# The end of attention joined to the output product: GpSimd rounds seven pairs of output weights, and the product's inputs get four buffers

## The chip, the cores and the metric

The kernel runs on one core of one Trainium2 chip. Its time is the device time of one execution in microseconds. A core has five engines that run at their own pace and wait for each other by semaphores: TensorE (PE, with PEld for its weight loads), VectorE (DVE), ScalarE (ACT), GpSimd (POOL) and SyncE (SP), which here only issues transfers. Transfers can be issued by SP and by GpSimd.

## The reference

A block of a transformer on 2 x 1024 tokens of width 512: latent attention with 32 heads and a gated feed-forward layer, both on the normalised input, added to it.

```python
x = L0_attn_x
xn = _layernorm(x, axis=-1)
x = x + _L0_attn_ref(xn, ...) + _L0_ffn_ref(xn, ...)
# attention, last lines
probs = jax.nn.softmax(scores, axis=-1)
out = jnp.einsum('bhst,bthd->bshd', probs, v).reshape(b, s, NH * V_DIM)
return out @ wo.T
```

In the kernel the heads' values stay in the latent space of 64, and `wkv_b`'s value part is multiplied into `wo` beforehand, so that the last product is a sum over 16 pairs of heads, of 128 rows each, with 512 columns.

## The kernel before

The program has three stages. `dense` makes the latents, the keys and the feed-forward part, which it keeps in memory. `attention` then runs 256 steps (`STEPS`), in 32 windows of eight (`WINS`, `WIN`; a window is one pair of heads of one of the two sequences). Behind them comes the output product, over 16 tiles of 128 tokens (`NT`). All order is written out by hand: each engine has its own loop, and semaphores join them.

A step treats one long and one short row tile of scores. TensorE multiplies the scores (`scores`), VectorE finds the least of each row (`least`), ScalarE takes the exponential (`exp`). Each product on TensorE is done in f16 halves: ScalarE rounds a value to its high half, VectorE subtracts that and so gets the low half (`high_long` and `low_long`, `high_short` and `low_short`). The long halves are turned by a transpose of SP's DMA queue (`turn`), the short ones by TensorE (`transposes`). Five steps later (`LAG`) TensorE multiplies them with the values (`values`), and VectorE divides (`outputs`) into a buffer that SP stores, a window at a time (`store`).

The output weights, `wo_out`, 16 pairs of 128 x 512 in f32, have to be scaled by a number (`inverse`) that is known eight steps before the end (`SCALE_AT`), and split: `out_high(p)` on ScalarE writes `woh`, `out_low(p)` on VectorE writes `wol`. Tile 0 of the product is special: its inputs are loaded by GpSimd (`load_first`), turned by TensorE in four chunks (`turn_back`), split by `back_high` and `back_low`, and summed in four blocks of twelve matmuls (`first_sums`), which stand among the last steps' `values`. `first_sums(c)` needs the weight pairs 4c to 4c + 3 and the turned chunk c. The third chunk's turn, `turn_back(2)`, stands in step 255, the fourth in step 257.

Each other tile has two units of eight pairs. A unit is loaded as f32 (`load_tile` on SP; tile 1 by GpSimd), split on ScalarE and VectorE (`unit_high`, `unit_low`) into one of four buffers, turned by a DMA transpose of SP (`turn_unit`), and multiplied by TensorE (`tile_sums`, 48 matmuls a tile). VectorE adds a tile's sum to the kept feed-forward part (`finish`), and GpSimd loads that part, adds the bias to it (`add_bias`) and stores the result. The loaded tiles have two buffers in turn: the space of the queries, `qf` for even tiles, `qh` and `ql` for odd ones.

SP's queue is one row of transfers, in which a transfer that waits holds all behind it. At the join it has the last transposes of `turn`, then `load_tile(2)`, then for each tile its two transposes and the load of the tile two further on.

GpSimd rotates the queries up to the last window, and does nothing in the last eight steps but to issue loads.

## Time and profile before

| | us |
|---|---|
| time, median of 3 runs (lowest, highest) | 1358.83 (1356.51, 1365.57) |
| time of the profiled execution | 1357.25 |
| its span, first to last instruction | 1355.1 |
| TensorE busy | 1253.7 |
| VectorE busy | 1060.2 |
| ScalarE busy | 975.6 |
| GpSimd busy | 833.2 |

The profile counts an engine as busy while an instruction runs; waits and the issue of transfers by SP don't count. Matmuls overlap one another, so TensorE's pace is read from the starts of its rows. In the order of time, a row's start and its length stand first, then engine, line, operation, what is written and read, and how many like instructions the row joins; in square brackets stands how long the engine was idle before it, and what ended that.

### The profile page before, as it was taken

How to read it: one execution, taken by the hardware profiler on the slowest of the kernel's cores; microseconds unless marked ns; L12 is line 12 of the kernel's file. 1: busy time of each engine (PE TensorE's matmuls, PEld its weight loads, DVE VectorE, ACT ScalarE, POOL GpSimd, SP SyncE). 2: the span in 40 equal slices, each digit the busy share in tenths (PEclk: the TensorE clock that was granted, in tenths of full speed). 3: DMA queues.
4: the chain of work that ended last, by engine and by line, in shares of the span. 5: the costliest groups of instructions: out<-in, count | busy, mean ns of one | idle time of the engine just before them, and what ended most of it. 6: DMA issues, size and time to landing. Idle time of an engine off the chain costs nothing.

```text
span 1355.1 us, 32829 instructions
## 1 busy us (share of the span) xinstructions
PE 1253.7 (93%) x12984; PEld 818.3 (60%) x12984; DVE 1060.2 (78%) x1646; ACT 975.6 (72%) x1715; POOL 833.2 (61%) x828
## 2 busy tenths in 40 slices
PE   4999997999999999999999999999999997789997
PEld 2555544666667667666766666676676765334443
DVE  5765525999999999999999999999999998523221
ACT  6655626888988888888888888898898988411120
POOL 0124406888878787888788877888888880121211
PEclk9999997999999999999999999999999999999999
DMA  7121015899998999899799999999898899699995
GB/s 278 37 97 63 31 63 134 142 189 166 167 184 154 190 159 185 166 168 178 151 187 179 164 179 162 174 159 184 180 158 163 156 175 200 146 220 238 247 240 110
DMA packets 560648, 221.05 MB, mean 163 GB/s; under 512 B 504752, under 2 KB 540080, under 8 KB 559600
## 3 DMA queue, kind: packets, MB, share of 16 engines
q1 hardware_dynamic: 549072, 191.42, 74.6%
q0 software_dynamic: 11424, 27.54, 8.0%
q8 instruction: 103, 1.69, 0.5%
q14 instruction: 49, 0.40, 0.1%
HBM read 52.17 MB, written 25.17 MB: 57 GB/s over the span
## 4 chain that ended last, share of the span: by engine, by line
PE 38%; DVE 22%; ACT 9%; issue 8%; DMA 4%; POOL 2%; SPq 1%; ACTq 0%; DVEq 0%; POOLq 0%
DVE shift_sb L1233 8%; DVE prob_hl_sb L1239 8%; PE proj L923 6%; DMA prob_t_sb<-prob_hl_sb 3%; ACT prob_hl_sb L1074 3%; PE score_long L937 3%; PE flip L950 3%; PE score_long L938 3%; PE score_long L939 3%; PE score_long L1016 2%; PE score_long L1018 2%; PE score_long L1017 2%; PE acc L969 2%; PE acc L971 2%; PE acc L970 2%
## 5 line engine op out<-in xcount | busy, mean ns | idle before, releaser
L1239 DVE TENSOR_TENSOR prob_hl_sb<-prob_long_sb,prob_hl_sb 128x1024 f16<-128x1024 f32 (+3 forms) x256 | 360.5, 1408 | 0.0
L1233 DVE TENSOR_REDUCE shift_sb<-score_long 128x1 f32<-128x1024 f32 (+3 forms) x256 | 260.2, 1017 | 35.0 <-PE score_long L940 34.6
L1066 ACT ACTIVATE prob_long_sb<-score_long,shift_sb 128x1024 f32<-128x1024 f32 (+3 forms) x256 | 245.5, 959 | 55.4 <-DVE shift_sb L1233 54.6
L1074 ACT ACTIVATE prob_hl_sb<-prob_long_sb 128x1024 f16<-128x1024 f32 (+3 forms) x256 | 231.2, 903 | 0.0
L1186 POOL TENSOR_TENSOR qf_res<-qf_res,cosT_res 64x512 f32<-64x512 f32 x124 | 189.5, 1528 | 8.5
L1190 POOL TENSOR_TENSOR qf_res<-qf_res,rot_res 64x512 f32<-64x512 f32 x124 | 186.0, 1500 | 9.5
L937 PE MATMUL score_long<-key_hi_res,qh_res 128*128 128x512 f16 (+3 forms) x512 | 176.7, 345 | 3.7 <-PEq L47 3.3
L971 PE MATMUL acc<-ch_res,prob_t_sb 128*128 128x65 f16 x1664 | 178.2, 193 | 0.0
L970 PE MATMUL acc<-cl_res,prob_t_sb 128*128 128x64 f16 x1664 | 178.0, 192 | 0.0
L969 PE MATMUL acc<-ch_res,prob_t_sb 128*128 128x65 f16 x1664 | 177.8, 194 | 0.0
L938 PE MATMUL score_long<-key_lo_res,qh_res 128*128 128x512 f16 (+3 forms) x512 | 174.7, 341 | 0.0
L1172 POOL TENSOR_TENSOR ql_res<-qf_res,qh_res 128x512 f16<-128x512 f32 x124 | 142.3, 1168 | 52.2 <-ACT qh_res L1086 51.9
L1165 POOL DMA_DIRECT2D rot_res<-qf_res x248 | 124.4, 507 | 78.6 <-POOLq L47 38.7
L939 PE MATMUL score_long<-key_hi_res,ql_res 128*128 128x512 f16 (+3 forms) x512 | 171.2, 341 | 0.0
L1081 ACT ACTIVATE pth_short_sb<-flip 128x128 f16<-128x128 f32 (+3 forms) x256 | 112.2, 438 | 63.5 <-PE flip L950 62.7
L971 PEld LDWEIGHTS acc<-ch_res,prob_t_sb 128*128 128x128 f16 x1664 | 153.5, 97 | 0.0
L970 PEld LDWEIGHTS acc<-cl_res,prob_t_sb 128*128 128x128 f16 x1664 | 153.1, 99 | 0.0
L969 PEld LDWEIGHTS acc<-ch_res,prob_t_sb 128*128 128x128 f16 x1664 | 152.7, 97 | 0.0
L1183 POOL TENSOR_TENSOR rot_res<-rot_res,sinT_res 128x512 f32<-128x512 f32 x62 | 108.1, 1743 | 52.4 <-DMA rot_res<-qf_res 52.3
L1066 ACT ACTIVATE prob_short_sb<-score_short,shift_sb 128x128 f32<-128x128 f32 (+3 forms) x256 | 134.9, 527 | 0.0
L1245 DVE TENSOR_TENSOR ptl_short_sb<-flip,pth_short_sb 128x128 f16<-128x128 f32 (+3 forms) x256 | 123.0, 480 | 4.2 <-ACT pth_short_sb L1081 2.3
L1233 DVE TENSOR_REDUCE shift_sb<-score_short 128x1 f32<-128x128 f32 (+3 forms) x256 | 122.6, 479 | 0.8 <-PE score_short L940 0.8
(250 smaller groups left out, 3228.2 us busy)
## 6 DMA issues: line engine op xcount, KB each, us to landing
rot_res<-qf_res POOLq DMA_DIRECT2D x256, 64.0 KB, 3.2
kept_o<-o_sb SPq DMA_DIRECT2D x32, 512.0 KB, 4.2
wo_sb<-wo SPq DMA_DIRECT2D x16, 512.0 KB, 4.4
qf_res<-kept_o SPq DMA_DIRECT2D x14, 512.0 KB, 6.6
prob_t_sb<-prob_hl_sb SPq DMA_TRANSPOSE x286, 4.5
x_sb<-x SPq DMA_DIRECT2D x4, 1024.0 KB, 7.2
y_sb<-x SPq DMA_DIRECT2D x16, 256.0 KB, 3.2
kept_y<-y_sb SPq DMA_DIRECT2D x16, 256.0 KB, 2.0
```

The costliest lines, as they stand in the source:

```text
L937: nc.tensor.matmul(out, qh[:, row, q], key_hi[:, head, at], start=True, stop=False)
L938: nc.tensor.matmul(out, qh[:, row, q], key_lo[:, head, at], start=False, stop=False)
L939: nc.tensor.matmul(out, ql[:, row, q], key_hi[:, head, at], start=False, stop=not last)
L969: nc.tensor.matmul(acc[:, at:at + KVL + 1], hi, high, start=(j == 0), stop=False)
L970: nc.tensor.matmul(acc[:, at:at + KVL], hi, low, start=False, stop=False)
L971: mm = nc.tensor.matmul(acc[:, at:at + KVL + 1], lo, high, start=False, stop=(j == i))
L1066: nc.scalar.activation(prob[kind][:, s % 2, 0:width(s, kind)], score_of(s, kind), ACT.Exp, bias=shift[:, s % (2 * WIN), kind:kind + 1], sc ...
L1074: nc.scalar.activation(prob_hl[:, s % NHL, 0:n], prob[LONG][:, s % 2, 0:n], ACT.Copy).then_inc(hi_ready, 1)
L1186: op = nc.gpsimd.tensor_tensor(qf[rows, c, h, :], qf[rows, c, h, :], cosT[rows, at], ALU.mult)
L1190: nc.gpsimd.tensor_tensor(qf[rows, c, h, :], qf[rows, c, h, :], rot[rows, c, :], ALU.add).then_inc(rot_add, 1)
L1233: nc.vector.tensor_reduce(shift[:, s % (2 * WIN), kind:kind + 1], score_of(s, kind), AX.X, ALU.min).then_inc(shift_ready[kind], 1)
L1239: nc.vector.tensor_tensor(prob_hl[:, s % NHL, n:2 * n], prob[LONG][:, s % 2, 0:n], prob_hl[:, s % NHL, 0:n], ALU.subtract).then_inc(lo_rea ...
```

## The change

- `POOL_PAIRS` = 7: the pairs 0 to 6 of the output weights are scaled and split on GpSimd (`out_pair`): it scales `wo_out` in place, copies it to f16 in `woh`, and subtracts into `wol`. `first_sums` waits for GpSimd's semaphore for these. ScalarE and VectorE keep nine pairs.
- GpSimd's own row: behind its first loads the seven pairs, with the load of tile 1's first half after the fourth, and only then the last strip of tile 0 and tile 1's second half.
- VectorE in step 256: the last long low half first, then pair 7, the short low half, then the outputs. The units of tile 1 are split among the weights, `unit_low(0)` before the outputs of step 253, `unit_low(1)` behind them; ScalarE likewise.
- The loaded tiles have four buffers: the two of before and `key_hi` and `key_lo`, which no step reads behind the last scores. Tiles 2 and 3 go there. SP loads tile 2 right behind the last `turn`, tile 3 between tile 1's two transposes, tile 4 behind them, and from then on the tile three further on.
- SP stores window 30 ahead of the transpose of step 253.

The core of the diff:

```diff
+    POOL_PAIRS = 7
...
-        even_o, odd_o = qf[:].rearrange("p c h t -> p c (h t)"), [
-            flat(a[:, 0:2, :], "p r t").bitcast(F32) for a in (qh, ql)]
+        halves = lambda a: [a[:, 0:PG * P], a[:, PG * P:]]
+        o_tiles = [halves(flat(qf[:], "p c h t")), [flat(a[:, 0:2, :], "p r t").bitcast(F32) for a in (qh, ql)],
+                   halves(flat(key_hi[:], "p k t").bitcast(F32)), halves(flat(key_lo[:], "p k t").bitcast(F32))]
...
+                if s == STEPS - 3:
+                    store(w - 1)
                 turn(s)
...
+                if i < 4:
+                    sp.wait_ge(score_mm[SHORT], STEPS)
+                    sp.wait_ge(o_out[0], 16 * (WINS // 2))
+                elif i == 4:
+                    sp.wait_ge(back_mm, CHUNKS)
+                else:
+                    sp.wait_ge(ol_ready, G * (i - 4))
...
-            sp.wait_ge(back_mm, CHUNKS)
             load_tile(2)
-            for i in range(1, NT):
+            turn_unit(0)
+            load_tile(3)
+            turn_unit(1)
+            load_tile(4)
+            for i in range(2, NT):
...
-                if i + 2 < NT:
-                    load_tile(i + 2)
+                if i + 3 < NT:
+                    load_tile(i + 3)
...
-                    pe.wait_ge(wol_ready, p + 1)
+                    if p < POOL_PAIRS:
+                        pe.wait_ge(pool_wol, p + 1)
+                    else:
+                        pe.wait_ge(wol_ready, p - POOL_PAIRS + 1)
...
-            for p in range(CP):
+            out_high(POOL_PAIRS)
+            high_short(STEPS - 1)
+            for p in range(POOL_PAIRS + 1, PAIRS // 2 + 2):
                 out_high(p)
-            high_short(STEPS - 1)
-            for p in range(CP, 3 * PAIRS // 4):
+            unit_high(0)
+            for p in range(PAIRS // 2 + 2, 3 * PAIRS // 4):
                 out_high(p)
...
+            def out_pair(p):
+                nc.gpsimd.tensor_scalar(wo_out[:, p, :], wo_out[:, p, :], inverse[:], None, ALU.mult).then_inc(pool_scaled, 1)
+                pool.wait_ge(pool_scaled, p + 1)
+                nc.gpsimd.tensor_copy(woh[:, p, :], wo_out[:, p, :]).then_inc(pool_woh, 1)
+                pool.wait_ge(pool_woh, p + 1)
+                nc.gpsimd.tensor_tensor(wol[:, p, :], wo_out[:, p, :], woh[:, p, :], ALU.subtract).then_inc(pool_wol, 1)
...
+            pool.wait_ge(wo_ready, WINS)
+            pool.wait_ge(scale_ready, 2)
+            for p in range(POOL_PAIRS):
+                if p == 4:
+                    pool.wait_ge(score_mm[SHORT], STEPS - WIN)
+                    load_first(1, 0, 0, PG, one_in[0])
+                out_pair(p)
             pool.wait_ge(o_out[0], 16 * (WINS // 2))
             load_first(0, 1, PAIRS - 1, PAIRS, last_in)
...
                 if s == STEPS:
-                    for p in range(CP):
-                        out_low(p)
+                    low_long(s - 1)
+                    out_low(POOL_PAIRS)
+                    low_short(s - 1)
                 if t >= 0 and t % 2 == 1:
                     outputs(t)
...
                 if s == STEPS:
-                    for p in range(CP, 3 * PAIRS // 4):
+                    for p in range(POOL_PAIRS + 1, 3 * PAIRS // 4):
                         out_low(p)
+                    unit_low(0)
                 if s == STEPS + 2:
                     for p in range(3 * PAIRS // 4, PAIRS):
                         out_low(p)
-                    for v in range(G):
-                        unit_low(v)
+                    unit_low(1)
```

What stands on VectorE at the end of the steps, before, from the low half of step 254 on (`wol_sb` are low halves of the output weights, `rot_res` the low half of a turned chunk, `prob_hl_sb<-qh_res` that of tile 1's first unit):

```order
L1239 TENSOR_TENSOR prob_hl_sb<-prob_long_sb,prob_hl_sb 128x768 [waits hi_ready]
L1277 SCALAR_TENSOR_TENSOR wol_sb<-wo_out,inverse_sb,woh_sb 128x512 [waits woh_ready] x4
L1259 RECIPROCAL rtot_sb<-acc 128x4 [waits pv_mm]
L1264 TENSOR_TENSOR o_sb<-acc,rtot_sb 128x4x64 [waits rtot_ready]
L1245 TENSOR_TENSOR ptl_short_sb<-flip,pth_short_sb 128x512 [waits pth_ready]
L1239 TENSOR_TENSOR prob_hl_sb<-prob_long_sb,prob_hl_sb 128x640 [waits hi_ready]
L1271 SCALAR_TENSOR_TENSOR rot_res<-proj,first_hi_sb 128x512 [waits bh_ready]
L1277 SCALAR_TENSOR_TENSOR wol_sb<-wo_out,inverse_sb,woh_sb 128x512 [waits woh_ready] x8
```

And now, from the same place (line numbers have moved by 32):

```order
L1271 TENSOR_TENSOR prob_hl_sb<-prob_long_sb,prob_hl_sb 128x768 [waits hi_ready]
L1271 TENSOR_TENSOR prob_hl_sb<-prob_long_sb,prob_hl_sb 128x640 [waits hi_ready]
L1309 SCALAR_TENSOR_TENSOR wol_sb<-wo_out,inverse_sb,woh_sb 128x512 [waits woh_ready]
L1277 TENSOR_TENSOR ptl_short_sb<-flip,pth_short_sb 128x512 [waits pth_ready]
L1291 RECIPROCAL rtot_sb<-acc 128x4 [waits pv_mm]
L1296 TENSOR_TENSOR o_sb<-acc,rtot_sb 128x4x64 [waits rtot_ready]
L1303 SCALAR_TENSOR_TENSOR rot_res<-proj,first_hi_sb 128x512 [waits bh_ready]
L1309 SCALAR_TENSOR_TENSOR wol_sb<-wo_out,inverse_sb,woh_sb 128x512 [waits woh_ready] x4
L1316 SCALAR_TENSOR_TENSOR prob_hl_sb<-qh_res,prob_hl_sb 128x1024 [waits oh_ready]
```

The last long half (128x640) has moved ahead of weights and outputs, one weight pair stands in the place of four, four in that of eight, and tile 1's first unit follows at once.

SP's queue at the join, before, from the transpose of step 254 on (`qf_res<-kept_o` is half of an even tile, `qh_res` and `ql_res` an odd one, `L874` a unit's transpose):

```order
L844 DMA_TRANSPOSE prob_t_sb<-prob_hl_sb 128x12x128 [waits pv_mm,lo_ready]
L844 DMA_TRANSPOSE prob_t_sb<-prob_hl_sb 128x10x128 [waits pv_mm,lo_ready]
L881 DMA qf_res<-kept_o 128x8x128 [waits back_mm]
L881 DMA qf_res<-kept_o 128x8x128
L874 DMA_TRANSPOSE prob_t_sb<-prob_hl_sb 128x16x128 [waits pv_mm,ol_ready] x2
L881 DMA qh_res<-kept_o 128x8x128
```

And now:

```order
L847 DMA_TRANSPOSE prob_t_sb<-prob_hl_sb 128x12x128 [waits pv_mm,lo_ready]
L847 DMA_TRANSPOSE prob_t_sb<-prob_hl_sb 128x10x128 [waits pv_mm,lo_ready]
L893 DMA key_hi_res<-kept_o 128x8x128 [waits o_out0,score_short]
L893 DMA key_hi_res<-kept_o 128x8x128
L879 DMA_TRANSPOSE prob_t_sb<-prob_hl_sb 128x16x128 [waits pv_mm,ol_ready]
L893 DMA key_lo_res<-kept_o 128x8x128 [waits o_out0,score_short]
L893 DMA key_lo_res<-kept_o 128x8x128
L879 DMA_TRANSPOSE prob_t_sb<-prob_hl_sb 128x16x128 [waits pv_mm,ol_ready]
L893 DMA qf_res<-kept_o 128x8x128 [waits back_mm]
```

Tile 2 goes to the key's space and no longer waits for the last turned chunk (`back_mm`), and each of tile 1's transposes has two more loads ahead of it.

GpSimd's row now, behind its first loads (of the pairs the first stands here):

```order
L1239 DMA wqk_sb<-b 128x512
L1227 ISA
L1227 TENSOR_SCALAR wo_out<-wo_out,inverse_sb 128x512 [waits scale_ready,wo_ready]
L1229 CAST woh_sb<-wo_out 128x512 [waits pool_scaled]
L1231 TENSOR_TENSOR wol_sb<-wo_out,woh_sb 128x512 [waits pool_woh]
```

Behind the bias load, where the load of the last strip stood, an instruction that reloads GpSimd's library and the pairs have come in.

## Rows read from the trace of the kernel before

**Rows 1.** Busy by stretch: length, us busy (instructions) of PE, PEld, DVE, ACT, POOL; PEclk, DMA, GB/s
```profile
1092.00:1120.20 28.20, 25.14 (x342) 17.62 (x341) 27.02 (x43) 24.75 (x45) 23.68 (x22) 1.00 0.91 162
1120.20:1149.30 29.10, 24.67 (x333) 17.96 (x331) 25.23 (x45) 23.74 (x38) 0.54 (x1) 0.94 1.03 199
...
1179.40:1216.80 37.40, 33.26 (x144) 14.27 (x145) 7.13 (x7) 6.35 (x6) 7.34 (x8) 0.95 1.10 223
1216.80:1347.50 130.70, 126.01 (x576) 55.59 (x576) 35.50 (x34) 21.16 (x20) 26.19 (x34) 1.00 1.00 218
```

**Rows 2.** Order of time of TensorE at the join: start, length, instruction, idle before
```profile
1147.59 0.64 PE L992 MATMUL proj<-ident_res,qf_res 128*128 128x128 f32 x4
1152.08 0.59 PE L1001 MATMUL score_long<-woh_sb,first_hi_sb 128*128 128x512 f16 x1 [3.86 <-DVE wol_sb L1277]
...
1156.73 0.52 PE L1003 MATMUL score_long<-woh_sb,rot_res 128*128 128x512 f16 x1
...
1161.92 0.38 PE L1001 MATMUL score_long<-woh_sb,first_hi_sb 128*128 128x512 f16 x1 [3.42 <-DVE wol_sb L1277]
...
1164.29 0.38 PE L1003 MATMUL score_long<-woh_sb,rot_res 128*128 128x512 f16 x1
...
1165.32 0.64 PE L992 MATMUL proj<-ident_res,qf_res 128*128 128x128 f32 x4
...
1171.45 0.38 PE L1001 MATMUL score_long<-woh_sb,first_hi_sb 128*128 128x512 f16 x1 [2.08 <-DVE wol_sb L1277]
...
1179.43 0.39 PE L1016 MATMUL score_long<-woh_sb,prob_t_sb 128*128 128x512 f16 x1 [3.60 <-DMA prob_t_sb<-prob_hl_sb]
```

**Rows 3.** Who waited for whom from 1120 to the end: us, times, longest
```profile
PE score_long L1001 <- DVE wol_sb L1277: 9.4, 3, 3.9
```

**Rows 4.** Order of time of VectorE at the join
```profile
1124.44 0.13 DVE L1316 TENSOR_SCALAR scale_sb<-size_sb 128x1 f32<-128x1 f32 x1
...
1151.19 2.74 DVE L1277 SCALAR_TENSOR_TENSOR wol_sb<-wo_out,inverse_sb,woh_sb 128x512 f16<-128x512 f32 x4 [1.24 <-ACT woh_sb L1109]
1158.54 0.18 DVE L1259 RECIPROCAL rtot_sb<-acc 128x4 f32<-128x4 f32 x1 [4.62 <-PE acc L971]
1158.76 0.42 DVE L1264 TENSOR_TENSOR o_sb<-acc,rtot_sb 128x256 f32<-128x256 f32 x1
...
1159.70 0.82 DVE L1239 TENSOR_TENSOR prob_hl_sb<-prob_long_sb,prob_hl_sb 128x640 f16<-128x640 f32 x1
1160.43 0.69 DVE L1271 SCALAR_TENSOR_TENSOR rot_res<-proj,first_hi_sb 128x512 f16<-128x512 f32 x1
1161.03 5.38 DVE L1277 SCALAR_TENSOR_TENSOR wol_sb<-wo_out,inverse_sb,woh_sb 128x512 f16<-128x512 f32 x8
...
1173.20 1.22 DVE L1284 SCALAR_TENSOR_TENSOR prob_hl_sb<-qh_res,prob_hl_sb 128x1024 f16<-128x1024 f32 x1
```

**Rows 5.** Groups of GpSimd's instructions by line and shape: count, busy us, mean ns
```profile
L1172 POOL TENSOR_TENSOR ql_res<-qf_res,qh_res 128x512 f16<-128x512 f32 x124 | 142.3, 1168 | 52.2 <-ACT qh_res L1086 51.9
...
L1183 POOL TENSOR_TENSOR rot_res<-rot_res,sinT_res 128x512 f32<-128x512 f32 x62 | 108.1, 1743 | 52.4 <-DMA rot_res<-qf_res 52.3
...
L1204 POOL TENSOR_TENSOR wf_res<-wf_res,wqk_sb 128x512 f32<-128x512 f32 x8 | 10.3, 1292 | 27.0 <-DMA wf_res<-kept_y 27.0
...
L190 POOL COPY qn_sb<-qn_sb 128x128 f32<-128x128 f32 x8 | 3.1, 387 | 0.0
```

**Rows 6.** VectorE's long subtraction by shape, whole execution, then 1124 to 1151
```profile
L1239 DVE TENSOR_TENSOR prob_hl_sb<-prob_long_sb,prob_hl_sb 128x896 f16<-128x896 f32 x64 | 121.1, 1893 | 0.0
...
L1239 DVE TENSOR_TENSOR prob_hl_sb<-prob_long_sb,prob_hl_sb 128x896 f16<-128x896 f32 x2 | 2.2, 1082 | 0.0
```

**Rows 7.** Order of time of ScalarE: the table loads of the last window
```profile
1120.95 1.28 ACT L1142 ACT_TABLE_LOAD   x1
...
1123.02 1.28 ACT L1066 ACT_TABLE_LOAD   x1
```

**Rows 8.** The units' transposes, one line's view: 30 transfers, issue to landing
```profile
DMA to landing us min/median/max: 4.3/5.7/10.5
```

**Rows 9.** The page's transfers: who issued, count, KB each, median us from issue to landing
```profile
qf_res<-kept_o SPq DMA_DIRECT2D x14, 512.0 KB, 6.6
```

More of the change, by code:

```diff
@@ L750, in attention @@
             sem(n) for n in ("osq_ready", "norm_mm", "size_ready", "scale_ready", "set_ready"))
-        woh_ready, wol_ready = sem("woh_ready"), sem("wol_ready")
+        woh_ready, wol_ready, pool_scaled, pool_woh, pool_wol = (
+            sem(n) for n in ("woh_ready", "wol_ready", "pool_scaled", "pool_woh", "pool_wol"))
         first_in, second_in, last_in, back_mm, bh_ready, bl_ready = (
@@ L754, in attention @@
         one_in = [sem(f"one_in{g}") for g in range(G)]
-        tile_in = [[sem(f"tile_in{j}{g}") for g in range(G)] for j in range(2)]
+        tile_in = [[sem(f"tile_in{j}{g}") for g in range(G)] for j in range(4)]
         sum_in, b3_in, y_init = [sem("sum_in0"), sem("sum_in1")], sem("b3_in"), sem("y_init")
@@ L818, in o_of @@
         def o_of(t, g):
-            return even_o[:, g, :] if t % 2 == 0 else odd_o[g]
+            return o_tiles[t % 4][g]
         def o_in(t, g):
-            return (one_in[g], 16) if t == 1 else (tile_in[t % 2][g], 16 * (t // 2))
+            return (one_in[g], 16) if t == 1 else (tile_in[t % 4][g], 16 * ((t + 2) // 4))
         @block.sync
@@ L863, in _ @@
                     load_w(p + 2)
-                if u == LAG and w >= 1:
+                if u == LAG and 1 <= w < WINS - 1:
                     store(w - 1)
@@ L882, in load_tile @@
                                  scr["o"][g * PG:(g + 1) * PG, b, :, at].rearrange("q p c -> p q c")
-                                 ).then_inc(tile_in[i % 2][g], 16)
-            sp.wait_ge(back_mm, CHUNKS)
+                                 ).then_inc(tile_in[i % 4][g], 16)
             load_tile(2)
-            for i in range(1, NT):
+            turn_unit(0)
[3 more added lines that the diff above has]
+            for i in range(2, NT):
                 for g in range(G):
@@ L1153, in _ @@
                 out_high(p)
-            for v in range(UNITS):
+            for v in range(1, UNITS):
                 unit_high(v)
@@ L1212, in _ @@
             pool.dma_start(b3, io["b3"].broadcast_to([P, H])).then_inc(b3_in, 16)
+            pool.wait_ge(wo_ready, WINS)
[5 more added lines that the diff above has]
+                out_pair(p)
             pool.wait_ge(o_out[0], 16 * (WINS // 2))
             load_first(0, 1, PAIRS - 1, PAIRS, last_in)
-            pool.wait_ge(score_mm[SHORT], STEPS - WIN)
-            load_first(1, 0, 0, PG, one_in[0])
             load_first(1, 1, PG, PAIRS, one_in[1])
@@ L1275, in out_low @@
             def out_low(p):
-                dve.wait_ge(woh_ready, p + 1)
+                dve.wait_ge(woh_ready, p - POOL_PAIRS + 1)
                 nc.vector.scalar_tensor_tensor(out=wol[:, p, :], in0=wo_out[:, p, :], scalar=inverse[:], in1=woh[:, p, :],
@@ L1300, in _ @@
                 if s == STEPS:
-                    for p in range(CP):
-                        out_low(p)
+                    low_long(s - 1)
+                    out_low(POOL_PAIRS)
+                    low_short(s - 1)
                 if t >= 0 and t % 2 == 1:
                     outputs(t)
-                if 1 <= s <= STEPS:
+                if 1 <= s < STEPS:
                     low_short(s - 1)
```

## The prediction

> **What bounds the kernel now.** I read the busy time by stretch first [rows 1]. The last eight steps of attention take 29.10 us, with VectorE busy for 25.23 and GpSimd for 0.54. The fifteen tiles of the output product follow from 1179.4 to 1347.5, 168.1 us, though their 720 matmuls need 155: twelve take 1164.29 - 1161.92 = 2.37 us between the first and the last start, 0.2155 each [rows 2]. The first three tiles take 37.4 us against 31.0, the other twelve 130.7 against 124.1, 10.89 a tile. The transfers are busy there to a share of 1.00 to 1.10, so a tile has no room to spare on either side.
>
> Between the two stages lies a join of some 30 us, 1149.3 to 1179.4. The waits name its owner: TensorE waited 9.4 us in three waits for the low halves of the output weights [rows 3]. TensorE's own order of time shows where [rows 2]: it is done with the third turned block at 1147.59 + 0.64 = 1148.2, stands until 1152.08 (idle 3.86), then runs twelve matmuls at half pace (1152.08 to 1156.73, 0.42 each, so 2.3 us lost), stands 3.42 more at 1161.92, 2.08 at 1171.45 and 3.60 at 1179.43, there for the first transposed tile. VectorE's rows say why [rows 4]: sixteen low halves in runs of four (2.74 us), eight (5.38) and four, the last long probability half (128x640) only at 1159.70, behind the first run and behind a wait of 4.62 us on TensorE, and the first tile's halves at 1173.20. A last transpose cannot start before 1160.5, nor the first tile's before 1174.4.
>
> **The change part by part.** *Seven pairs on GpSimd.* Each is a scaling in place, a copy to f16 and a subtraction. The subtraction is in the trace with the same shape and types, 1.168 us [rows 5]. The other two have one input and no row. Below, a copy of 128x128 takes 0.387; above, a 128x512 multiply of two inputs takes 1.743. I take 0.8 for each, nearer the copy, as it has one input too. A pair is 1.168 + 1.6 = 2.8 us (bounds 1.9 and 4.7), seven are 19.4 (13.6 to 32.6); one DMA issue adds 0.9, and waits behind VectorE's long subtractions some 3 (six of them, half a microsecond each). GpSimd is idle in these steps [rows 1] and the scale is there at 1124.6 [rows 4], so the pairs end near 1148 (1142 to 1161).
>
> The order of the changed program has one more instruction ahead of the first pair, a reload of GpSimd's library, which no row prices; nothing is the lower bound, and the upper one is what GpSimd can lose before TensorE stands for it, about 4 us. I take it as hidden. The Trainium skill (GPSIMD Engine Reference, Instruction dispatch) puts the first call after such a load at about 6 us; by that the pairs would end near 1154, about when TensorE wants the last; no run here shows it.
>
> TensorE wants pairs 1 to 4 at 1148.2 and pairs 5 to 7 some 4 us later. So the 3.86 us and the 2.3 us at half pace go.
>
> *What GpSimd costs VectorE.* VectorE's long subtraction (128x896) takes 1.082 us in the last steps, with GpSimd idle, and 1.893 in the mean of all [rows 6]. GpSimd now works through these steps, so about seven such subtractions grow. Bounds: 0 if all hide under waits, 7 x 0.81 = 5.7 if none does. The two stretches of eight steps give the middle [rows 1]: 28.20 with GpSimd busy for 23.68, against 29.10 with it idle but with two table loads and a square root on ScalarE, some 3.4 us from 1120.95 to the next exponential at 1124.3 [rows 7]; so 25.7 without them, about 2.0 less, allowing a little for the projections of the earlier stretch. **+2.0.** The Trainium skill (SBUF — State Buffer, SBUF: two separate sides) says the two engines share a port pair as an exclusive lock, so one blocks for the whole of the other's instruction. The trace agrees in kind, 1.893 against 1.082.
>
> *VectorE and SP in a new order.* The last long half now leads, near 1150.9 + 2.0 rather than 1160.5, and the loads of tiles 2 and 3 go into the key tiles, which are free after the last score. SP issues the first tile's transpose between these loads. I schedule TensorE from 1148.2, every price from [rows 2, 4]: four blocks of twelve matmuls, 2.59 each; four flips 0.5; values 0.9 a step (1164.29 + 0.22 to 1165.32, and the pipeline's tail). First block, flips, values, second block, values, turn (0.48), third block, values: 2.59 + 0.5 + 0.9 + 2.59 + 0.9 + 0.48 + 2.59 + 0.9 = 11.45, so 1159.7. There it does wait: VectorE must write an output (0.6), a turned half (0.6) and a weight half (0.68), ready at 1161.7. The fourth block goes at VectorE's pace, 2.7, and the last two values take 1.8: **1166.2**. The first tile's halves are ready near 1157.8, and its transpose lands 4.3 to 10.5 us later, 5.7 in the median [rows 8], about in time. Against 1179.4 this is 13.2 earlier; less 2.0 for the port and 1.5 for two bias adds of GpSimd (1.3 each [rows 5]) that now fall among VectorE's halves, and for semaphore hops: **-9.7** (the 1.5 between 0 and 3).
>
> *Tiles.* The transposes stand ahead of the loads of three tiles on, rather than two, but on the same queue and with the same bytes; in the steady part a tile's transposes still queue right behind a load. So I take 10.89 a tile there, and nothing for the four buffers as such. They do take away the stalls of the first three tiles, and the loads end one tile sooner, about 0.5: 15 x 10.89 - 0.5 = 162.9 against 168.1, **-5.2**. Bounds: 157 at TensorE's pace, 168 if the first tiles stall as before.
>
> *At nothing:* GpSimd's loads of the last strip and of tile 1's second half, now behind seven pairs (they are wanted near 1155 and 1160); the store of the last but one window, ahead of one transpose (TensorE reads what it turns some nine us later). Their cover is the 4 us between GpSimd's end and the third turned block.
>
> Sum: -9.7 - 5.2 = -14.9. The profiled execution took 1357.25 us (span 1355.1), 1.6 under the median; from it the sum gives 1342.4, from the median 1343.9. I take **1343**. About 1% (13.6 us) is what a measurement of this kernel can tell from no change.
>
> **The rivals.** *Pairs too slow or the port too dear.* At the upper bound the pairs end at 1161; TensorE stands for the seventh from 1154, and with the port at 5.7 the gain shrinks by 7 + 3.7 to 4: 1354. For it: the f32 multiply with contention, 1.743. Against it: the subtraction's steady 1.168. The Trainium skill (GPSIMD Engine Reference, Engine selection) sends elementwise work on a tile to VectorE, GpSimd being about twice as slow with two inputs; the rows, 1.168 against 0.68 for a low half on VectorE (2.74 for four) [rows 4, 5], lie near that.
>
> *The queue gives it back.* Between 1152 and the fourth tile's start some 11 MB are wanted: the loads of tiles 2 to 6 and half of tile 1, at 1 MB a tile [rows 9], eight unit transposes of 0.5 MB, and 1.5 MB of stores, results and kept parts. At 223 GB/s [rows 1] that is 49 us, so 1201, about where the forecast has that tile (1169.7 + 3 x 10.89 = 1202). If the queue also stands some 6 us while it waits for tile 1's halves, it is 1207, and the end 9.8 us earlier than before (from 1216.8): 1348.
>
> *Better.* No loss at the port, and the tiles run at TensorE's pace of 10.4 to 10.6: -13.2 + 1.5 - 10 = -22: 1336.
>
> *Slower.* Only GpSimd does it: the last strip is loaded after the seventh pair, and all that follows hangs on it. Wanted near 1154, they take the whole gain at 1169, which is 6.3 us a pair; at 8.3 us a pair the kernel is 1% slower, 1372. The dearest reading of the rows, three operations near 2 us each, touches the first figure.
>
> **How the numbers follow.** Forecast (1337 to 1347) 0.56; slow pairs or port 0.17; queue 0.12; better 0.10; slower than before 0.05. The forecast's own range has four fifths under 1345.2, so faster by over 1% is 0.8 x 0.56 + 0.10 = 0.55, slower 0.05, within 1% the rest, 0.40. From 1333 to 1354 no more than 2 in 10 is left out.
>
> **What would show it.** Right: no wait of TensorE at the first block, and that block at 0.2155 a matmul; the last long half within 2 us of the last step; the first tile product near 1170, the third tile near 1192; fifteen tiles in about 163. The long subtractions of the last window near 1.5 to 1.9 us show the port. Wrong: pairs over 4 us; TensorE waiting for a GpSimd semaphore at the second block; the turned block waiting for the last strip's load; the first three tiles still taking 37 us.

## The result, and the profile after

The changed kernel takes 1346.2 us (median; 1345.0 to 1350.4) against 1358.83: a ratio of 0.9889, with an interval of 0.9841 to 0.9938, so 1.1% faster, and the interval lies on both sides of 1%. The forecast was 1343 with a range of 1333 to 1354. The profiled execution is the median one, with a span of 1344.3 us against 1355.1. Of these 10.8 us, 1.5 lie ahead of the third turned block (1147.59 before, 1146.11 after), 3.3 between it and the first product of tile 1, and 6.0 in the fifteen tiles.

The busy time by stretch (the columns are those of [rows 1]): the last eight steps, the join, the first three tiles, the other twelve.

```profile
1119.60:1148.10 28.50, 24.79 (x340) 17.71 (x339) 26.08 (x45) 23.59 (x39) 23.50 (x20) 1.00 1.10 222
1146.10:1174.70 28.60, 20.87 (x196) 11.64 (x197) 19.47 (x23) 13.99 (x20) 11.19 (x10) 0.82 0.86 199
1174.70:1207.40 32.70, 31.33 (x149) 13.82 (x146) 9.56 (x11) 5.33 (x6) 5.30 (x8) 1.00 1.13 246
1207.40:1336.70 129.30, 125.47 (x577) 55.66 (x576) 33.95 (x34) 21.10 (x20) 27.58 (x36) 1.00 0.98 214
```

GpSimd now works through the eight steps (23.5 us busy), and they take 28.5 us instead of 29.1. The first three tiles take 32.7 instead of 37.4; the other twelve gain only 1.4. The join, from the third turned block to tile 1's first product, takes 28.6 us (31.8 before), at a mean granted clock of 0.82.

TensorE's order of time there, which answers to [rows 2]:

```profile
1146.11 0.66 PE L1007 MATMUL proj<-ident_res,qf_res 128*128 128x128 f32 x4 [0.27 <-DVE rot_res L1303]
1146.60 0.38 PE L1019 MATMUL score_long<-woh_sb,first_hi_sb 128*128 128x512 f16 x1
...
1148.98 0.38 PE L1021 MATMUL score_long<-woh_sb,rot_res 128*128 128x512 f16 x1
...
1153.68 0.39 PE L1019 MATMUL score_long<-woh_sb,first_hi_sb 128*128 128x512 f16 x1 [1.77 <-POOL wol_sb L1231]
...
1159.83 1.08 PE L1007 MATMUL proj<-ident_res,qf_res 128*128 128x128 f32 x4 [3.87 <-DMA qf_res<-kept_o]
1160.71 0.63 PE L1019 MATMUL score_long<-woh_sb,first_hi_sb 128*128 128x512 f16 x1
1161.13 0.63 PE L1020 MATMUL score_long<-wol_sb,first_hi_sb 128*128 128x512 f16 x1
...
1168.77 0.41 PE L1019 MATMUL score_long<-woh_sb,first_hi_sb 128*128 128x512 f16 x1 [2.08 <-DVE wol_sb L1309]
1168.98 0.62 PE L1020 MATMUL score_long<-wol_sb,first_hi_sb 128*128 128x512 f16 x1
1169.39 0.63 PE L1021 MATMUL score_long<-woh_sb,rot_res 128*128 128x512 f16 x1
...
1174.67 0.38 PE L1034 MATMUL score_long<-woh_sb,prob_t_sb 128*128 128x512 f16 x1
```

The first block follows the third turned block at once and at full pace. But TensorE stands 1.77 us for GpSimd's low halves in the second block and 3.87 for the load of the last strip, and the third block then runs at 0.43 us a matmul, half pace. So do eight of the fourth block's twelve, behind its wait of 2.08 for VectorE's low halves (which was there before too).

GpSimd's rows at the same place, with the end of its wait for the scale, one pair, the seventh, the strip's load and the two bias adds:

```profile
1124.18 1.57 POOL L1227 TENSOR_SCALAR wo_out<-wo_out,inverse_sb 128x512 f32<-128x512 f32 x1 [2.58 <-DVE scale_sb L1349]
...
1132.98 1.57 POOL L1227 TENSOR_SCALAR wo_out<-wo_out,inverse_sb 128x512 f32<-128x512 f32 x1
1134.62 0.61 POOL L1229 CAST woh_sb<-wo_out 128x512 f16<-128x512 f32 x1
1135.32 1.16 POOL L1231 TENSOR_TENSOR wol_sb<-wo_out,woh_sb 128x512 f16<-128x512 f32 x1
1136.45 1.56 POOL L1227 TENSOR_SCALAR wo_out<-wo_out,inverse_sb 128x512 f32<-128x512 f32 x1
...
1148.78 2.92 POOL L1227 TENSOR_SCALAR wo_out<-wo_out,inverse_sb 128x512 f32<-128x512 f32 x1
1151.77 0.61 POOL L1229 CAST woh_sb<-wo_out 128x512 f16<-128x512 f32 x1
1152.46 1.16 POOL L1231 TENSOR_TENSOR wol_sb<-wo_out,woh_sb 128x512 f16<-128x512 f32 x1
1153.56 0.61 POOL L1216 DMA_DIRECT2D qf_res<-kept_o  x1
...
1155.10 1.29 POOL L1224 TENSOR_TENSOR wf_res<-wf_res,wqk_sb 128x512 f32<-128x512 f32 x1
1156.33 1.27 POOL L1224 TENSOR_TENSOR wq_f_sb<-wq_f_sb,wqk_sb 128x512 f32<-128x512 f32 x1
```

A pair is 3.47 us where nothing disturbs it (1132.98 to 1136.45), and the seventh ends at 1153.6. The strip's load is issued there and TensorE goes on at 1159.83, 6.3 us later; before, the same load stood at 1152.40 and landed in 2.2. SyncE's own rows say what lies beside it: tile 2's load, 1 MB, is issued 0.4 us ahead of the strip's.

```profile
1153.19 1.31 SPq L893 DMA_DIRECT2D key_hi_res<-kept_o  x2
1160.65 2.90 SPq L879 DMA_TRANSPOSE prob_t_sb<-prob_hl_sb  x1
1163.64 1.15 SPq L893 DMA_DIRECT2D key_lo_res<-kept_o  x2
```

VectorE's rows, which answer to [rows 4]: the last two long halves, the four low halves ahead of the first unit, and that unit.

```profile
1147.77 2.58 DVE L1271 TENSOR_TENSOR prob_hl_sb<-prob_long_sb,prob_hl_sb 128x768 f16<-128x768 f32 x2
...
1153.03 6.45 DVE L1309 SCALAR_TENSOR_TENSOR wol_sb<-wo_out,inverse_sb,woh_sb 128x512 f16<-128x512 f32 x4
1159.41 1.21 DVE L1316 SCALAR_TENSOR_TENSOR prob_hl_sb<-qh_res,prob_hl_sb 128x1024 f16<-128x1024 f32 x1
```

The last long half is done by 1150.4 instead of 1160.5. Four low halves take 6.45 us where they took 2.74; the last 0.6 us of the seventh pair's subtraction and the two bias adds of GpSimd (1.29 and 1.27) lie beside them.

### The profile page after: what moved, and what is told of

Read it like the earlier page. It is cut to its first block, busy times and chain, and to the rows that moved or that the text cites. A ratio compares the mean times of both kernels' runs of the same rounds, so it can differ in the third digit from the quotient of the medians.

```text
span 1344.3 us, 32849 instructions
## 1 busy us (share of the span) xinstructions
PE 1251.6 (93%) x12984; PEld 816.6 (61%) x12984; DVE 1056.1 (79%) x1639; ACT 968.4 (72%) x1708; POOL 856.6 (64%) x849
## 4 chain that ended last, share of the span: by engine, by line
PE 39%; DVE 22%; ACT 9%; issue 8%; DMA 4%; POOL 2%; ACTq 0%; DVEq 0%; POOLq 0%
DVE shift_sb L1265 8%; DVE prob_hl_sb L1271 8%; PE proj L938 6%; DMA prob_t_sb<-prob_hl_sb 3%; ACT prob_hl_sb L1092 3%; PE score_long L952 3%; PE flip L965 3%; PE score_long L1034 3%; PE score_long L953 3%; PE score_long L1036 3%; PE score_long L954 3%; PE score_long L1035 3%; PE acc L984 2%; PE acc L986 2%; DVE ptl_short_sb L1277 2%
```

## The experiments

After the result the first theory was: the mechanism is right, and the strip, costed at nothing, took half of the join's gain. Its rival: the pairs and the port are the loss, and the strip only ends last.

Up to the third turned block these kernels differ little, yet it starts between 1144.4 and 1153.9 in their profiles. So I compare the profiles from that start on; the table gives what follows it, in us: the first product of tile 1, that of tile 4, and the start of the last three matmuls. There is one profile a kernel. The ratios are to the kernel before, run on the same chip; the variants ran on several chips, so between them the ratios and the last column say more than the times, and a few us of a time can come from ahead of that start.

| kernel | time | ratio (interval) | tile 1 | tile 4 | last product |
|---|---|---|---|---|---|
| before | 1358.83 | 1 | 31.8 | 69.2 | 199.1 |
| changed | 1346.2 | 0.9889 (0.9841 to 0.9938) | 28.6 | 61.3 | 189.8 |
| e1 strip first | 1346.71 | 0.9900 (0.9877 to 0.9923) | 20.9 | 62.6 | 191.0 |
| e2 tile 2 after a transpose | 1351.27 | 0.9934 (0.9910 to 0.9958) | 21.4 | 61.1 | 191.8 |
| e3 six pairs | 1350.0 | 0.9937 (0.9914 to 0.9959) | 22.4 | 61.3 | 191.5 |
| e4 pairs undone | 1352.82 | 0.9952 (0.9935 to 0.9969) | 27.5 | 65.5 | 195.8 |
| e5 tile 2 early (on e1) | 1349.73 | 0.9916 (0.9893 to 0.9939) | 20.9 | 59.9 | 184.7 |
| e6 half transposes (on e1) | 1331.94 | 0.9784 (0.9761 to 0.9807) | 20.8 | 51.9 | 175.6 |
| e7 tile 2 late | 1349.32 | 0.9906 (0.9880 to 0.9932) | 23.2 | 61.7 | 193.8 |
| e8 half transposes | 1342.89 | 0.9867 (0.9844 to 0.9889) | 24.1 | 55.2 | 180.2 |
| e9 turns first (on e1) | 1344.34 | 0.9904 (0.9874 to 0.9934) | 20.9 | 55.0 | 186.0 |
| e10 turns between (on e1) | 1337.44 | 0.9850 (0.9822 to 0.9878) | 20.9 | 57.1 | 180.7 |
| e11 on e9, GpSimd lighter | 1344.12 | 0.9907 (0.9874 to 0.9939) | 20.5 | 56.1 | 184.3 |
| e12 turns between alone | 1342.41 | 0.9880 (0.9841 to 0.9919) | 26.8 | 60.9 | 185.3 |

**e1, the strip ahead of the seventh pair.**

```diff
-                if s == STEPS - 3:
+                if s == STEPS - 4:
                     store(w - 1)
...
+                if p == 6:
+                    pool.wait_ge(o_out[0], 16 * (WINS // 2))
+                    load_first(0, 1, PAIRS - 1, PAIRS, last_in)
                 out_pair(p)
-            pool.wait_ge(o_out[0], 16 * (WINS // 2))
-            load_first(0, 1, PAIRS - 1, PAIRS, last_in)
```

> Edit: GpSimd issues the load of the first tile's last strip ahead of its seventh pair instead of behind it, and SyncE stores the last but one window a step earlier so that GpSimd need not wait for it. Theory (the strip, costed at nothing in the prediction, is the main loss): the strip lands near 1153 instead of 1159.7, TensorE's wait of 3.87 us for it goes, with the half pace after it (about 2.5 us over the third block); the seventh pair ends some 0.6 us later, so the wait of 1.77 at the second block grows to about 2.4. First product of tile 1 near 1168 instead of 1174.7, the whole near 1340 (1338 to 1342). Rival (slow pairs and the port with VectorE are the loss, the strip only ends last): TensorE stands as long for VectorE's halves and turned block, gain under 2 us, 1344 to 1347.

TensorE's wait for the strip is gone, and tile 1 starts 20.9 us after the third turned block instead of 28.6: 7.7 us, about as expected. The time is the same, and so is the way from the third turned block to the last product (191.0 against 189.8). The busy time by stretch (join, three tiles, twelve), then the wait of the tiles for their transposes (who for whom: us in total, times, longest) and TensorE's order of time in the first tiles:

```profile
1148.50:1169.40 20.90, 16.42 (x196) 9.86 (x197) 18.95 (x23) 13.16 (x19) 10.61 (x10) 1.00 0.98 207
1169.40:1211.10 41.70, 33.55 (x148) 14.00 (x144) 11.73 (x14) 6.35 (x7) 6.31 (x8) 0.96 1.15 213
1211.10:1340.20 129.10, 126.72 (x576) 56.40 (x576) 32.83 (x32) 21.13 (x20) 28.25 (x36) 0.99 0.97 214
```
```profile
PE score_long L1034 <- DMA prob_t_sb<-prob_hl_sb: 10.5, 9, 2.4
```
```profile
1177.12 0.39 PE L1034 MATMUL score_long<-woh_sb,prob_t_sb 128*128 128x512 f16 x1 [2.42 <-DMA prob_t_sb<-prob_hl_sb]
...
1178.47 0.63 PE L1036 MATMUL score_long<-woh_sb,prob_t_sb 128*128 128x512 f16 x1
...
1186.28 0.38 PE L1034 MATMUL score_long<-woh_sb,prob_t_sb 128*128 128x512 f16 x1 [2.12 <-DMA prob_t_sb<-prob_hl_sb]
```

The three tiles take 41.7 us instead of 32.7, with the transfers busy to 1.15: the tiles wait 10.5 us for transposes (5.2 in the changed kernel), and after the first wait shown, of 2.42, eight or so matmuls run at half pace (not after the one of 2.12). What the join gave, the first tiles took.

**e2, tile 2's load behind the first unit's transpose**, and **e3, six pairs on GpSimd.**

```diff
+            turn_unit(0)
             load_tile(2)
-            turn_unit(0)
             load_tile(3)
```
```diff
-    POOL_PAIRS = 7
+    POOL_PAIRS = 6
...
-            out_high(POOL_PAIRS)
+            for p in range(POOL_PAIRS, 8):
+                out_high(p)
...
```

> Edit: SyncE issues the first tile transpose ahead of the load of tile 2 (1 MB) instead of behind it; the strip's load stays behind the seventh pair. Theory (the strip takes 6.1 us from issue to landing because tile 2's load is on the transfer engines at the same time): it lands 2.5 to 3.5 us after its issue near 1153.6, so TensorE's wait of 3.87 shrinks to about 0.5 and the half pace after it goes: 1340 to 1342. Rival (it is the late issue alone, and tile 1's second half is in its way as well): it still lands after 1158, the whole within 2 us of 1346. A second cost to look for: tile 2's own transposes later, a wait at the third tile's start.

> Edit: GpSimd rounds six pairs of weights instead of seven, ScalarE and VectorE take the seventh together with their first. Theory (GpSimd's pairs cost 3.5 to 4.8 us each instead of the 2.8 of the prediction, so all behind them is late): GpSimd ends near 1148.8 as the prediction had it, the strip is issued then and lands by 1154, both waits of TensorE (1.77 and 3.87) shrink to under 0.5 each, VectorE has 0.7 to 1.1 more ahead of the second block: 1339 to 1341, first product of tile 1 near 1168. Rival (the loss is not at GpSimd's end): 1345 to 1347, since VectorE gets more work just where its halves are waited for.

In e2 the strip lands 2.5 us after its issue, so the megabyte beside it was what made it late; the seventh pair still ends late there. Both shorten the join by 6 to 7 us, and neither is faster than the changed kernel. The fourth tile starts at 61 to 63 us in the changed kernel, e1, e2 and e3, whether tile 1 starts at 21 or at 29. So the first theory is right on the join and wrong on the time.

**e4, the pairs undone, the rest kept** (POOL_PAIRS = 0; ScalarE and VectorE round four pairs ahead of the second block's, as before).

```diff
-    POOL_PAIRS = 7
+    POOL_PAIRS = 0
...
-            for p in range(POOL_PAIRS):
-                if p == 4:
-                    pool.wait_ge(score_mm[SHORT], STEPS - WIN)
-                    load_first(1, 0, 0, PG, one_in[0])
-                out_pair(p)
...
+            pool.wait_ge(score_mm[SHORT], STEPS - WIN)
+            load_first(1, 0, 0, PG, one_in[0])
...
```

> Edit: GpSimd rounds no pair, ScalarE and VectorE do all sixteen again, four of them ahead of the second block's products as in the kernel before; the four input buffers, the early last long half and the early first unit stay. Theory (the prediction's split: the join owes its gain to the pairs, the tiles theirs to the buffers and the order of the loads): the waits of TensorE for the output weights are back (about 9 us in all, 3 to 4 of them at the first block), first product of tile 1 near 1178 to 1180, tiles near 162 as with the pairs; the whole 1350 to 1353. For the port: the prediction's +2.0 us would make the last eight steps 2 us shorter here than with the pairs; the trace of the changed kernel says they stay within 0.7 of 28.5. Rival (the gain comes from the order of the queue alone): 1345 to 1347.

The time is the expected one, 1352.8; its split is not. Tile 1 starts 27.5 us after the third turned block, no later than with the pairs (28.6), as TensorE waits for the weights but not for the strip, which is loaded early here; the tiles take 168.2 us where I expected 162, and tile 2's load is issued 12.8 us after that block instead of 7.1. The buffers and the order alone are worth 0.5% of the time. The pairs bring another 0.5% against e1, which also has the early strip and ran on the same chip (0.9952 against 0.9900, intervals apart); against the changed kernel it is 0.6%, with intervals that touch. TensorE's waits for the output weights are back (who for whom), and the last eight steps, by stretch, show the port:

```profile
PE score_long L1019 <- DVE wol_sb L1305: 9.6, 5, 4.5
```
```profile
1118.40:1146.20 27.80, 23.23 (x333) 16.90 (x331) 25.32 (x45) 23.62 (x39) 0.54 (x1) 1.00 1.08 221
```

27.8 us with GpSimd idle, 28.5 with the pairs, both at a granted clock of 1.00: 0.7 us for the port there, from one profile each. (e1, e2, e3, e6, e10 and e12 take 30.1 in these steps with a clock of 0.94.)

**e5, tile 2's load ahead of the last two probability transposes (on e1)**, and **e7, that load behind the fourth turned block again (on the changed kernel).**

```diff
+                if s == STEPS - 2:
+                    load_tile(2)
                 turn(s)
```
```diff
+                if i == 2:
+                    sp.wait_ge(back_mm, CHUNKS)
                 if i < 4:
```

> Edit, on top of the strip-first kernel: SyncE issues the load of tile 2 ahead of the last two probability transposes instead of behind them, some 6 us earlier (2 us after the third turned block's start instead of 7.8). So far the last product comes 181 to 183 us after the issue of tile 2's load in the kernel before, in the changed one and in three of its four variants, wherever TensorE's join ends. Theory A (the tiles hang on the chain of transfers that this load begins): the end moves with it, 1340 to 1342 against 1346.7 of the strip-first kernel. Theory B (the transfer engines are full from the third turned block on, so one megabyte earlier makes other transfers later): within 2 us of 1346.7. Theory C (the prediction's: join and tiles add up, TensorE leads): the same or slower, as the last values wait for their transposes.

> Edit, on the changed kernel: the load of tile 2 waits for the fourth turned block again, as in the kernel before (some 14 us after the third turned block's start instead of 7). The strip then has the transfer engines to itself. Theory C (the prediction's sum, with the strip as the join's loss): the strip lands in 2.5 us, the join shrinks by 7 us and the tiles stay: 1339 to 1341. Theory A: the end moves with the load, later by 3 to 7 us: 1349 to 1353, with the join some 7 us shorter and the tiles 10 or more longer. Theory B: 1346 to 1350, as the engines stand idle for some microseconds before the load.

Counted from the third turned block, e5's load comes 5.6 us earlier than e1's and brings nothing (1349.7); e7's comes 4.8 us later than the changed kernel's and costs 2 or 3, if anything (1349.3, and the intervals overlap). e5's profile is of its fastest execution (1341.6) and fits theory A; its median does not, and in e2 and e10, below, 175 and 174 us lie between that load and the last product, not 181 to 183, though there the order behind the load is another. So theory A is not borne out, but not excluded. Of theory C the join's part holds (23.2), the time does not. B fits the medians best.

**e6 and e8, half the transposed bytes**, on e1 and on the changed kernel. They leave the low halves of the tiles' inputs out of the result.

```diff
-                sp.dma_start_transpose(prob_t[:, v % NPT], prob_hl[:, v % NHL])
+                sp.dma_start_transpose(prob_t[:, v % NPT, 0:PG, :], prob_hl[:, v % NHL, 0:PG * P])
...
-                        hi, lo = prob_t[:, v % NPT, k, :], prob_t[:, v % NPT, PG + k, :]
+                        hi, lo = prob_t[:, v % NPT, k, :], prob_t[:, v % NPT, k, :]
```

> Edit, on top of the strip-first kernel: the tiles' transposes carry only the high halves (0.25 MB instead of 0.5 each, 28 of them), and the products read the high halves twice; the low halves are left out of the result. Same matmuls, same waits, half the transposed bytes. If the transfers bound the tiles (A and B): the stalls of the first four tiles go, the tiles take 156 to 159 us instead of 170.1, the whole 1333 to 1337. If they do not (the order of waits among SyncE, ScalarE and VectorE): tiles over 166 us, the whole over 1342.

> Edit, on the changed kernel: the tiles' transposes carry only the high halves, as in the half-transposes variant of the strip-first kernel (low halves left out of the result). The join is untouched (tile 1's first product 28.5 us after the third turned block's start), the tiles fall from 161.3 to 156 to 158: 1340 to 1343. Against the same edit on the strip-first kernel this gives what the late strip costs when transfers do not bind: 7 us by the prediction's step and by A and B alike; if under 2, the strip was no loss even then.

e6 by stretch (join, three tiles, twelve), and its transposes from issue to landing (the tiles' line):

```profile
1146.00:1166.90 20.90, 16.39 (x196) 9.83 (x197) 18.97 (x23) 13.75 (x20) 10.63 (x10) 1.00 0.97 214
1166.90:1198.00 31.10, 31.10 (x150) 14.13 (x147) 10.64 (x11) 7.53 (x8) 6.10 (x7) 1.00 1.10 231
1198.00:1322.40 124.40, 124.40 (x577) 56.20 (x575) 35.01 (x34) 18.80 (x18) 28.42 (x36) 1.00 0.75 171
```
```profile
DMA to landing us min/median/max: 3.1/4.3/7.2
```

This settles that the transfers bind the tiles, as A and B have it. With the same matmuls and the same waits TensorE never stands in the tiles: 31.1 us for three, 10.36 a tile, and the join's 20.9 stay. The time falls by 15 us against e1. In e1 the median landing is 7.3. In the changed kernel the same edit brings 3 in the medians, with intervals that overlap, and 9.6 from the third turned block on (180.2 against 189.8). e6 and e8 differ by 4.6 us from that block on (11 in the medians; the rest lies ahead of the block, where the two hardly differ): with the transfers light, the late strip costs something. I had expected 7.

**e9, e10 and e12, the queue in another order.** e9 puts both transposes of a tile ahead of the next load and loads two tiles on; e10 also splits the load (transpose, half a load, transpose, half a load); e12 is e10's order on the changed kernel, with the strip late. This is the order of e10 and e12; `load_tile` gets the halves to load as an argument:

```diff
             turn_unit(0)
+            turn_unit(1)
             load_tile(3)
-            turn_unit(1)
-            load_tile(4)
             for i in range(2, NT):
                 for g in range(G):
                     turn_unit(G * (i - 1) + g)
-                if i == 2:
-                    store(WINS - 1)
-                if i + 3 < NT:
-                    load_tile(i + 3)
+                    if i + 2 < NT:
+                        load_tile(i + 2, [g])
+                    if i == 2 and g == 1:
+                        store(WINS - 1)
```

> Edit, on top of the strip-first kernel: SyncE's order puts both transposes of a tile ahead of the load that follows them, and loads run two tiles on instead of three (so by the fourth tile's start 1 MB less has been carried). Theory (transfers bind from the third turned block to the fourth tile, and the loads three tiles on take the engines from the transposes that TensorE waits for): the stalls of the first three tiles shrink from 9 us to under 4, the tiles take 161 to 165 us instead of 170.1 with the join kept at 20.9, the whole 1336 to 1342. Rival (every byte is as dear wherever it stands, and a lead of two tiles brings the stalls back later): 1345 to 1348.

> Edit, on top of the strip-first kernel: as the turns-first variant, and from the second tile on the two halves of a load stand between the transposes (transpose, half a load, transpose, half a load), so no transpose stands behind a whole megabyte. Theory (it is the megabyte ahead of a transpose that makes it land 8 to 11 us after its issue): transposes land 5 to 7 us after their issue, tiles 159 to 164 us, the whole 1335 to 1341, a little under the turns-first variant. Rival (the sum of bytes alone counts): the same as that variant within 2 us.

> Edit, on the changed kernel itself: SyncE's queue in the order of the turns-between variant (both transposes of the first unit pair ahead of the third tile's load, then transpose, half a load, transpose, half a load), with the strip and the store left where the change put them. The strip-first kernel with this order took 1337.4, the strip-first kernel alone 1346.7, the changed kernel 1346.2. If the late strip costs its 7 us wherever the queue lets TensorE have them: join near 24 to 28.5 us, tiles 157 to 160, the whole 1341 to 1345. If the order of the queue is all: within 2 us of 1337.4. If the tiles, beginning later, need the order as little as the changed kernel's did: 1345 to 1347.

e10 is faster than the kernel before: 1337.4, a ratio of 0.985. Its slowest execution (1339.6) is under the fastest of the changed kernel (1345.0, on another chip), though the intervals of the two ratios overlap; from the third turned block on it takes 180.7 us against 189.8. Its stretches, and the tiles' wait for transposes:

```profile
1148.60:1169.50 20.90, 16.39 (x196) 9.84 (x197) 18.97 (x23) 13.05 (x19) 10.63 (x10) 1.00 0.86 181
1169.50:1205.70 36.20, 33.09 (x150) 14.38 (x147) 10.61 (x11) 7.13 (x7) 6.82 (x8) 0.95 1.11 251
1205.70:1330.10 124.40, 124.40 (x577) 56.21 (x575) 35.01 (x34) 20.35 (x20) 28.53 (x35) 1.00 1.02 225
```
```profile
PE score_long L1033 <- DMA prob_t_sb<-prob_hl_sb: 2.2, 1, 2.2
```

It carries the same megabytes as e1 over the whole stage, and the twelve later tiles run at TensorE's pace. So theory B in its plain form, that the sum of bytes alone sets the tiles' time, does not hold: from the third turned block to tile 4 (rates times lengths of the rows) some 12.9 MB take 57.1 us here and 13.2 MB 62.6 in e1, and in the first three tiles the transfers move 251 GB/s here and 213 in e1, at busy shares of 1.11 and 1.15. The reason that I gave for e10's gain missed: the transposes do not land sooner (median 7.1 us, 9.2 at most, against 6.2 and 10.1 in e9). Which of its parts evens out the waits is open. e9 alone is not told from e1 by its time. e12 gives 1342.4: an interval that overlaps both e10's and the changed kernel's, so by the times it is not settled what the late strip costs beside this order; the profiles differ by 4.6 us from the third turned block on, as e6 and e8 do.

**e11, GpSimd lighter (on e9).**

```diff
-                nc.gpsimd.tensor_scalar(wo_out[:, p, :], wo_out[:, p, :], inverse[:], None, ALU.mult)
+                nc.gpsimd.tensor_tensor(wo_out[:, p, :], wo_out[:, p, :], inverse[:].broadcast_to([P, H]), ALU.mult)
...
+            pool.wait_ge(ol_ready, 1)
             add_bias(0)
```

> Edit, on top of the turns-first variant: GpSimd scales the weights with a two-input multiply by the broadcast scale instead of the one-input form with a scale per partition, and its two bias adds wait for the first unit's low half. By the rows of the changed kernel the two-input subtraction takes 1.16 us and the one-input scaling 1.56, so a pair is 0.4 us shorter and the seventh ends 2.8 us earlier; VectorE's four low halves, 5.92 us beside the bias adds, fall to about 3. If the tiles are no longer bound by transfers: 2 to 4 us under the turns-first variant. If they still are: the join is 3 to 5 us shorter and the tiles as much longer, the whole within 1.5 us of that variant. If a two-input multiply with one operand repeated costs what the other multiplies of GpSimd do (1.74): the pairs end later, no gain in the join.

The same time as e9, and the join is only 0.4 us shorter. The operations answer as expected, in GpSimd's and VectorE's order of time:

```profile
1141.72 1.05 POOL L1226 TENSOR_TENSOR wo_out<-wo_out,inverse_sb 128x512 f32<-128x512 f32 x1
```
```profile
1156.92 2.73 DVE L1310 SCALAR_TENSOR_TENSOR wol_sb<-wo_out,inverse_sb,woh_sb 128x512 f16<-128x512 f32 x4
1159.56 1.22 DVE L1317 SCALAR_TENSOR_TENSOR prob_hl_sb<-qh_res,prob_hl_sb 128x1024 f16<-128x1024 f32 x1
```

With no instruction of GpSimd beside them four low halves take 2.73 us again, and the next four, beside the moved bias adds, take 3.38; so the 6.45 above were GpSimd's doing.

## Why the prediction was right and where it was wrong

**The time** lies 3 us over the forecast and well inside the range, and the sign is right. The sum behind it is not right in its parts.

**The first block** is right: no wait, full pace, 3.86 and 2.3 us gone. **The last long half** is right too: done by 1150.4, the forecast had it begin near 1152.9. **The library's reload** was hidden, as taken: GpSimd's last wait ahead of the pairs is for VectorE's scale, and its first scaling begins 0.2 us after that scale's end at 1123.99. The Trainium skill (GPSIMD Engine Reference, Instruction dispatch) puts the first call after such a load at about 6 us; here only 2.58 us of idle time lie ahead of the first scaling, and it takes 1.57 us like a later one, so no 6 us are seen.

**The pair** was mis-sized: 3.47 us undisturbed, 4.2 in the mean from 1124.18 to 1153.6, for 2.8. The cast was dearer in my book than on the chip (0.61 for 0.8), and the scaling was booked at half its price (0.8 for 1.56, up to 2.92 beside VectorE). So the pairs ended at 1153.6, inside the bounds of 1142 to 1161, 5.6 us after the forecast's 1148, and TensorE waited 1.77 us for them. With that, three of the four signs of "wrong" that the prediction named came: pairs over 4 us, this wait, and the turned block's wait for the strip; the fourth, three tiles at 37 us, did not (32.7).

**The port** was +2.0 in the steps; 0.7 was measured at the same clock (28.5 against e4's 27.8). The stretch of before from which I worked it out had a granted clock of 0.94 [rows 1], which I did not take out. The sign named for the port came in part: the ten long subtractions of these steps have a median of 1.07 us, and the longest takes 1.85. The port's price fell later, on four low halves: 3.7 us instead of a part of 1.5. The Trainium skill (SBUF — State Buffer, SBUF: two separate sides) says that one of the two engines is blocked while the other holds the shared port. The rows agree: some 3.2 of the 3.7 us are the lengths of the GpSimd instructions beside the halves, and e11 shows them gone with these instructions.

**The strip at nothing** is the step of the join that failed. Its cover of 4 us was used up by the late pairs (the prediction puts this cover ahead of the third turned block, which by its own times starts within 2 us of GpSimd's end; the room lies ahead of the fourth, the one that needs the strip). And its load took 6.1 us instead of 2.2 beside tile 2's megabyte, which the change itself had moved there. TensorE's 3.87 us, the half pace of the third block (2.4 us more than at full pace) and that of the fourth (1.7) are 8.0 us; e1 takes 7.7 back, as it has a new wait of 0.60 us in the third block. So the first product of tile 1 came 4.8 us earlier and not 9.7.

**The sum** is the step that failed for the time: it added the join's -9.7 and the tiles' -5.2 as if each could be had alone. e1 has the join that the forecast wanted (tile 1 starts at 1169.4 in its profile, forecast 1169.7) and takes the same time as the changed kernel, since the first three tiles then take 41.7 us. The measured tiles' term, -6.0, looks like the forecast's -5.2, but by luck, as its reason is another: the first tiles stalled little because they began late. A time inside the range thus hides a join that gave half of its forecast. The rival "the queue gives it back" came nearer: it put the fourth tile at 1207 and the time at 1348 if the queue stands some 6 us for tile 1's halves. SyncE's rows show 6.2 us between tile 2's load and the first unit's transpose (1154.50 to 1160.65), and the fourth tile came at 1207.4. It had a chance of 0.12 and should have been the main case, with the join's gain capped by it. e6 shows the cap by lifting it. That the cap follows from the bytes alone, as the rival works it out, is not shown: e10 moves it by the order of the queue.

## What to carry to other kernels

A shorter wait is worth only what the next stage can take up: where transfers are busy to a share of 1.0 in the stage behind, estimate by bytes when that stage can reach its steady pace, and cap the gain by it before adding terms (an estimate only, since the same queue moved 213 to 251 GB/s in the first three tiles, with its order). A prefetch that is moved forward becomes the neighbour of every small load that the critical path still needs, so price those loads with it in flight. And where the queue is full, try its order, small pieces of loads between the transfers that are waited for: with the join already short it brought (e10 against e1, 0.985 against 0.990, two intervals that just touch; 180.7 against 191.0 us from the third turned block on) what taking TensorE's waits away had not.

## What the hardware showed that was not expected

GpSimd's scaling of 128x512 f32 by a scale per partition takes 1.56 us undisturbed with one tensor input; the same product as a two-input multiply with the scale broadcast takes 1.05 undisturbed (e11; up to 2.02 beside VectorE), less than its subtraction (1.16). In the last eight steps half of the variants ran 30.1 us at a mean granted clock of 0.94 and the others 28.4 to 29.0 (27.8 without the pairs) at 1.00, up to there on much the same code; what decides between them was not tried.
